# A two-layer graph attention kernel: low parts of the first two batches' heads 1 to 3 made by GpSimd

### What is the reference?

```python
def gat_layer(x, mask, W, a_src, a_dst, bias, concat):
    xl = (x @ W).reshape(B, N, H, F)              # layer 1: H=4, F=128; layer 2: H=1, F=256
    asrc = einsum('bnhf,hf->bnh', xl, a_src)
    adst = einsum('bnhf,hf->bnh', xl, a_dst)
    e = leaky_relu(asrc[:, :, None, :] + adst[:, None, :, :], 0.2)
    e = where(mask[..., None], e, -1e9)
    attn = softmax(e, axis=1)
    out = einsum('bsdh,bshf->bdhf', attn, xl)     # heads side by side, or their mean
    return out + bias
mask = (adj > 0) | eye(N)
h = elu(gat_layer(x, mask, W1, ..., concat=True))
h = gat_layer(h, mask, W2, ..., concat=False)
return layernorm(x + h)                           # x (8, 1024, 256) f32, adj (8, 1024, 1024) i32
```

### What does the change do?

GpSimd makes the low parts of heads 1 to 3 of batches 0 and 1 in two operations each: it scales the unscaled feature tile into the buffer `y`, then subtracts the high part. VectorE keeps head 0. For batch 1, ScalarE makes the high parts head by head (four tiles of a head in each of 8 slots) where it made four heads of a tile in each. TensorE waits for each head's low parts, the copy of batch 2's features waits for batch 1's, and the first loads of residuals into `y` wait until GpSimd is done with it.

```diff
@@ semaphores and predicates
-    L_FIRST_LOW = (None, None, tuple(range(1, T + 1)), tuple(L - 1 for L in L_PROJ1))
+            first_scaled = sem("first_scaled")
+            def by_heads(b):
+                return split and first(b, 2)
+            def first_parts(b, q):
+                return (b * (H - 1) + q) * T
             def low1_slot(i, n):
-                return S1 - 1 + max(0, n - 2) if first(i, 0) else S1 + n
+                return S1 + n
@@ sync: load_residual
                     hold(sp, out_stored[d % XR], 16 * (2 * b + d // XR + 1))
+                    if split and first(b, 1):
+                        sp.wait_ge(first_lo, first_parts(2, 0))
@@ tensor: aggregate1
-                    if split and first(i, 1) and u >= 1 and 0 in blocks:
-                        pe.wait_ge(first_lo, u * T)
+                    if by_heads(i) and u >= 1 and 0 in blocks:
+                        pe.wait_ge(first_lo, first_parts(i, u))
@@ scalar: copy_raw1
-                    if split and first(b, 2) and not first(b, 1):
-                        act.wait_ge(first_lo, (H - 2) * T + n + 1)
+                    if split and first(b, 3) and not first(b, 1):
+                        act.wait_ge(first_lo, first_parts(b - 1, H - 2) + n + 1)
@@ scalar: finish_first becomes finish_by_heads
-                def finish_first(q):
+                def finish_by_heads(b, q, tiles):
-                    if q == 0:
-                        act.wait_ge(E1_ready, 1)
-                        act.wait_ge(v1_raw, T)
+                    if q == 0 and 0 in tiles:
+                        act.wait_ge(E1_ready, b + 1)
+                        act.wait_ge(v1_raw, (b + 1) * T)
+                        if b >= 1:
+                            act.wait_ge(agg1_done, b * S1)
                         nc.scalar.mul(v1s[:, :, :, 0, F], E1[:], VSCALE)
-                    for n in range(T):
+                    for n in tiles:
                         nc.scalar.activation(v1s[:, n, q, 0, 0:F], raw1[:, n, q * F:(q + 1) * F], ACT.Copy,
                                              scale=E1[:, n, q:q + 1]).then_inc(first_hi if q else v1_hi, 1)
@@ scalar: body
                         if split and first(i, 0) and L == v1_slot(i, 0):
                             for q in range(H):
-                                finish_first(q)
+                                finish_by_heads(0, q, range(T))
                         for n in range(T):
-                            if nxt and not (split and first(i, 0)) and L == v1_slot(i, n):
+                            if by_heads(i + 1) and l1 and L == v1_slot(i, n):
+                                finish_by_heads(i + 1, n // 2, range(n % 2 * GB, n % 2 * GB + GB))
+                            elif nxt and not (split and first(i, 0)) and L == v1_slot(i, n):
                                 finish_v1(i + 1, n, l1)
@@ gpsimd
+                def scale_by_heads(b, k):
+                    q, n = divmod(k + T, T)
+                    pool.wait_ge(first_hi, first_parts(b, 0) + k + 1)
+                    if b * (H - 1) * T + k >= XR:
+                        pool.wait_ge(first_lo, first_parts(b, 0) + k - XR + 1)
+                    nc.gpsimd.tensor_scalar(y[:, k % XR, 0:F], raw1[:, n, q * F:(q + 1) * F], E1[:, n, q:q + 1], None,
+                                            ALU.mult).then_inc(first_scaled, 1)
+                def low_part_by_heads(b, k):
+                    q, n = divmod(k + T, T)
+                    pool.wait_ge(first_scaled, first_parts(b, 0) + k + 1)
+                    nc.gpsimd.tensor_tensor(v1s[:, n, q, 1, 0:F], y[:, k % XR, 0:F], v1s[:, n, q, 0, 0:F],
+                                            ALU.subtract).then_inc(first_lo, 1)
+                def low_parts_by_heads(b):
+                    parts = (H - 1) * T
+                    for k in range(parts + 1):
+                        if k < parts:
+                            scale_by_heads(b, k)
+                        if k >= 1:
+                            low_part_by_heads(b, k - 1)
                 def body(i, par):
+                    if by_heads(i + 1):
+                        low_parts_by_heads(i + 1)
                     for L in range(SLOTS + 1):
@@ vector: low_part1
-                    if not in_place(b):
-                        for q in range(H):
-                            last = nc.vector.scalar_tensor_tensor(out=v1s[:, n, q, 1, 0:F], in0=raw1[:, n, q * F:(q + 1) * F],
-                                                                  scalar=E1[:, n, q:q + 1], in1=v1s[:, n, q, 0, 0:F],
-                                                                  op0=ALU.mult, op1=ALU.subtract)
-                        last.then_inc(v1_lo, 1)
+                    if by_heads(b):
+                        nc.vector.scalar_tensor_tensor(out=v1s[:, n, 0, 1, 0:F], in0=raw1[:, n, 0:F],
+                                                       scalar=E1[:, n, 0:1], in1=v1s[:, n, 0, 0, 0:F],
+                                                       op0=ALU.mult, op1=ALU.subtract).then_inc(v1_lo, 1)
                         return
@@ vector: low_part_first (a function of one such operation for tile n, head q of batch 0) is removed; body
-                            if split and nxt and not first(i, 0) and L == low1_slot(i, n):
+                            if split and nxt and L == low1_slot(i, n):
                                 low_part1(n, i + 1)
-                        if split and first(i, 0) and S1 <= L < SLOTS:
-                            low_part_first(L - S1, 0)
-                        if split and first(i, 0) and L == SLOTS:
-                            for n in range(T):
-                                low_part_first(n, 1)
-                        if split and first(i, 1) and l1:
-                            for q in range(2, H):
-                                if L in L_FIRST_LOW[q]:
-                                    low_part_first(L_FIRST_LOW[q].index(L), q)
```

More of the change, by code:

```diff
@@ L1359, in low_part1 @@
                                             v1s[:, n, :, 0, 0:F], ALU.subtract).then_inc(v1_lo, 1)
[L1361 to L1369, removed]
                 def low_part2(n, i):
```

### What does the profiler show before the change?

The page is one execution under the profiler, slowest core; times in us unless marked ns, Lnnn a source line. Parts: engine busy times, 40 slices in busy tenths (PEclk is TensorE's granted clock), DMA queues, the critical chain, the costliest instruction groups (busy, mean ns, idle before and its releaser), DMA issues.

```text
span 832.3 us, 24481 instructions
## 1 busy us (share of the span) xinstructions
PE 784.3 (94%) x9337; PEld 718.0 (86%) x9337; DVE 712.3 (86%) x1587; ACT 545.4 (66%) x1666; POOL 167.2 (20%) x235
## 2 busy tenths in 40 slices
PE   7779988999999999999999999999999999999995
PEld 6568967998899988999899988899889998998884
DVE  4699878799988999799988998889988998997395
ACT  4767882877758676777858677576857767554331
POOL 0000000021610046010630126101450116211231
PEclk9799999999999999999999999999999999999998
DMA  8226341335235233444233352352433341240011
GB/s 272 102 83 173 111 70 51 91 128 174 70 110 155 105 126 83 116 142 147 83 92 98 120 179 73 111 172 82 126 90 97 122 159 53 86 126 2 14 39 56
DMA packets 75470, 89.27 MB, mean 107 GB/s; under 512 B 35984, under 2 KB 62288, under 8 KB 75344
## 3 DMA queue, kind: packets, MB, share of 16 engines
q1 hardware_dynamic: 75344, 87.62, 34.9%
HBM read 71.70 MB, written 8.55 MB: 96 GB/s over the span
## 4 chain that ended last, share of the span: by engine, by line
PE 57%; DVE 24%; issue 6%; ACT 5%; DMA 4%; POOL 3%; SPq 0%; POOLq 0%; DVEq 0%; ACTq 0%
PE acc L726 12%; PE acc L728 12%; PE acc L727 12%; PE pair_ps L668 10%; DVE p L1158 8%; PE pair_ps L656 7%; DVE p L1167 5%; PE htr_ps L664 2%; DVE v L1377 2%; DVE hT L1180 2%; ACT z L863 1%; POOL rstd L1086 1%; DMA y<-in_x_dram 1%; DVE v L1353 1%; DVE rden L1172 1%
## 5 line engine op out<-in xcount | busy, mean ns | idle before, releaser
L726 PE MATMUL acc<-v,p 128*128 128x129 f16 (+1 forms) x2528 | 497.2, 231 | 8.6 <-DVE v L1353 3.8
L728 PE MATMUL acc<-v,p 128*128 128x129 f16 (+1 forms) x2528 | 496.7, 230 | 0.0
L727 PE MATMUL acc<-v,p 128*128 128x129 f16 (+1 forms) x2528 | 496.5, 230 | 0.0
L1158 DVE SCALAR_TENSOR_TENSOR p<-G,ug,mask 128x1024 f32<-128x1024 f32 x248 | 317.6, 1281 | 4.1 <-DMA G<-g_rows 4.1
L726 PEld LDWEIGHTS acc<-v,p 128*128 128x128 f16 x2528 | 249.6, 99 | 18.6 <-DVE v L1367 5.6
L727 PEld LDWEIGHTS acc<-v,p 128*128 128x128 f16 x2528 | 248.5, 98 | 13.9
L728 PEld LDWEIGHTS acc<-v,p 128*128 128x128 f16 x2528 | 247.0, 98 | 6.6
L1093 POOL TENSOR_TENSOR y<-y,bias 128x256 f32<-128x256 f32 x48 | 47.2, 988 | 388.8 <-DMA y<-in_x_dram 388.3
L668 PE MATMUL pair_ps<-w,hT 128*128 128x258 f32 x512 | 121.7, 382 | 3.6 <-ACT raw L1006 2.0
L852 ACT ACTIVATE z<-acc,rden 128x128 f32<-128x128 f32 x256 | 89.5, 368 | 45.7 <-DVE rden L1172 44.1
L668 PEld LDWEIGHTS pair_ps<-w,hT 128*128 128x128 f32 x512 | 92.6, 190 | 17.6 <-DVE hT L1180 2.8
(11 more groups left out here) (171 smaller groups left out, 972.8 us busy)
## 6 DMA issues: line engine op xcount, KB each, us to landing
adj<-in_adj_dram SPq DMA_DIRECT2D x64, 512.0 KB, 5.1
G<-g_rows SPq DMA_DIRECT2D x38, 512.0 KB, 4.1
x_t<-in_x_dram SPq DMA_DIRECT2D x64, 128.0 KB, 3.8
y<-in_x_dram SPq DMA_DIRECT2D x48, 128.0 KB, 4.0
out_dram<-y SPq DMA_DIRECT2D x48, 128.0 KB, 1.7
raw<-in_x_dram SPq DMA_DIRECT2D x16, 128.0 KB, 3.5
out_dram<-raw SPq DMA_DIRECT2D x16, 128.0 KB, 1.8
xT<-x_parts SPq DMA_TRANSPOSE x56, 2.6
```

Source lines behind the costliest of these rows:

```text
L726: nc.tensor.matmul(dst, p_hi, v_lo, start=(s == 0), stop=False)
L727: nc.tensor.matmul(dst, p_hi, v_hi, start=False, stop=False)
L728: return nc.tensor.matmul(dst, p_lo, v_hi, start=False, stop=(s == T - 1))
L1158: nc.vector.scalar_tensor_tensor(out=p[:, (par + u) % 2, s, :], in0=pair_ps[:] if in_psum else G1[:, u % 2, :], scalar=ug1[:, par, 0, s * ...
```

### What were the times without the change?

| | |
|---|---|
| median of 3 runs | 835.25 us (833.25 to 836.79) |
| profiled execution: its time, its span | 834.44 us, 832.3 us |
| TensorE matmuls, busy | 784.3 us, 94% |
| VectorE, busy | 712.3 us, 86% |
| ScalarE, busy | 545.4 us, 66% |
| GpSimd, busy | 167.2 us, 20% |

### What happened to the run time?

The kernel now needs 1.1% more time.

The changed kernel takes 843.93 us (842.25 to 844.25), the kernel before 834.99 us beside it: a ratio of 1.0107, 95% interval 1.0095 to 1.0118, so 8.9 us are lost where a gain of 7.0 us was forecast (828.3 us against the 835.25 us known then). The profiled execution has a span of 840.4 us, before 832.3 us.

What follows compares the result with a forecast made beforehand. VectorE was taken to bound the kernel in 33 to 47 and 113 to 132 us, TensorE later. 835.25 - 3 - 4.5 = 827.75 us; with half a microsecond of waiting for GpSimd, 828.3 us, range 824.5 to 834.5.

Steps and rivals of the forecast that it cites:

- VectorE bounds the two stretches and TensorE has slack: In 33 to 47 us VectorE is busy 14.00 us, TensorE 8.97; in 113 to 132 us 19.00 against 12.90.
- 3 us from batch 0 and 4.5 us from batch 1: Gains from low parts leaving VectorE: 3 us in batch 0; 4.5 us in batch 1, mostly TensorE's two 1.90 us waits.
- The copy of the next features would be wanted at about 130.5 us, and GpSimd would begin at about 116 us: Batch 1: GpSimd begins at about 116 us; the next features' copy, at 136.25 us before, is wanted at about 130.5 us.
- A part costs GpSimd 0.9 us, so the seventeenth is there at 131 us: Batch 1: two operations of an estimated 0.45 us per low part; 17 parts from 116 us end at 131 us.
- Batch 0's 24 parts last from about 38 to 60 us, in time: Batch 0: GpSimd makes 24 low parts from about 38 to 60 us, in time.
- it just about fits: Batch 1: the seventeenth part at 131 us just about meets the next features' copy, wanted at about 130.5 us.
- The rival named in the prediction: GpSimd takes 1.6 us a part; seventeenth at 143 us, ScalarE then TensorE stand about 12 us, 839 us; slower by over 0.5%: 0.11.

### Why was the prediction wrong?

The main cause: beside VectorE's weights operations, which read two inputs from SBUF, GpSimd was held off, and a low part took it 2.3 us there and 1.61 us on average in batch 1, where 0.9 us was forecast. So ScalarE's copy of the next batch's first features stood 17.1 us for the seventeenth part, and TensorE 12.2 us behind it; in batch 0 the same stand was 4.5 and 4.0 us. That took the whole gain (8.1 us, measured with the stands nearly gone) and 8.9 us more: 843.93 us instead of 828.3 us, outside the range of 824.5 to 834.5 us.

Point by point:

- **VectorE bounds the two stretches and TensorE has slack: right.** In 113 to 132 us TensorE did 142 matmuls with the change against 74 before, in 33 to 47 us 109 against 96. TensorE began batch 1's head 0 in one piece at 127.5 us, where it had stood twice for 1.90 us, until 131.55 us.
- **3 us from batch 0 and 4.5 us from batch 1: about right in sum, once nothing stands; the split was not measured.** With three heads' weights read from PSUM and batch 2's projections in later slots the changed kernel took 827.11 us beside 835.24 us, 8.1 us less.
- **The copy of the next features would be wanted at about 130.5 us, and GpSimd would begin at about 116 us: right within 1.2 us.** The projection ahead of the copy ended at 129.05 + 1.49 = 130.5 us, and GpSimd began at 117.2 us.
- **A part costs GpSimd 0.9 us, so the seventeenth is there at 131 us: this step failed.** It was scaled from a row in which a 256-column addition took 0.72 us. With nothing against it the part is not far off: 0.60 us for the scaling and 0.43 us for the subtraction, 0.97 us from part to part. But beside VectorE's weights, which read both the spread row and the mask from SBUF, the same two operations took up to 2.14 and 1.51 us. Eight parts took 2.3 us each, until VectorE stood at 135 us, and the nine behind them 0.98 us each. The seventeenth part landed at 144.6 us.
- **Batch 0's 24 parts last from about 38 to 60 us, in time: this failed by the same price.** They lasted from 35.6 to 74.2 us; the seventeenth landed at 65.7 us, and ScalarE's copy had been waiting for it for 4.5 us.
- **The step behind it, "it just about fits", had no margin.** Even 0.97 us a part from 117.2 us gives 133.7 us, 3 us after the copy was wanted. Such a chain needed a price for GpSimd beside the weights operation. The row used for it, at 209.71 us, stood beside VectorE operations with at most one tensor input in SBUF. The trace of the kernel before held the other price too: beside a weights operation the same addition took 1.75 us, where its median is 0.73 us.

```profile
702.20 1.75 POOL L1093 TENSOR_TENSOR y<-y,bias 128x256 f32<-128x256 f32 x1 [1.58 <-DMA y<-in_x_dram]
...
702.09 1.28 DVE L1158 SCALAR_TENSOR_TENSOR p<-G,ug,mask 128x1024 f32<-128x1024 f32 x1
```

- **The rival named in the prediction is what happened.** It had 1.6 us a part, the seventeenth at 143 us, a stand of 12 us and 839 us; it came with 1.61 us, 144.6 us, 12.2 us on TensorE. Some of that is luck: 1.6 us was no price that GpSimd had anywhere, but came out as the average of 2.3 and 0.98 us, the second of which it had only because the others stood. The rival also left out batch 0's stand of 4.0 us and TensorE's slow projection behind each stand (2.76 us where 1.49 us was usual), which more than cover what lies between 839 and 843.93 us. A kernel slower by over 0.5% was given a chance of 0.11.

That the slowness is VectorE's two inputs in SBUF, and not GpSimd's own or other traffic, was shown by moving one of the inputs, with one point left open. With the weights of three heads read from PSUM and nothing else changed, VectorE's operation lasted 1.26 us as before, GpSimd's part fell to about 1.0 us just there and stayed slow where the weights still read both inputs from SBUF, and the time fell from 843.93 to 834.75 us; the same edit in the kernel before gave 835.36 us, no change. The open point: the input moved was the larger one, and that the number of inputs decides, and not the bytes, rests on one short row, in which a VectorE operation with one float32 input in SBUF left GpSimd's addition at its median of 0.73 us. The Trainium skill states a rule for this in "SBUF — State Buffer", section "Who interferes with whom": a VectorE instruction with two SBUF inputs contends with a GpSimd instruction that reads SBUF, since its second input comes through the shared read interface, and one with at most one SBUF input, outside the two-port modes, does not. By that rule both new GpSimd operations meet each weights operation; the traces agree, with 0.60 us beside weights that read PSUM and the mask, against 1.57 to 2.14 us for the scaling where it began inside one that reads two inputs from SBUF.

That the loss reaches the end through the copy was shown from the other side. With batch 2's projections moved to later slots, the copy's wait fell from 17.1 to 9.3 us and the time to 838.78 us; the same move in the kernel before changed nothing (834.59 us). TensorE's wait fell from 12.2 to 6.5 us. The move did not bring all back, because VectorE, no longer standing, held GpSimd off for longer: the seventeenth part came at 152.6 us. With both edits the copy's wait was 1.4 us and the time 827.11 us. With batch 0's parts alone on GpSimd the time was 836.81 us, so about 2 of the 8.9 us are batch 0's and about 7 batch 1's.

### What carries over to other kernels?

Work taken from VectorE to GpSimd to relieve VectorE runs exactly while VectorE is full, so price it from rows in which GpSimd ran beside the very operation that fills VectorE, and look at where that operation's inputs lie; here the price was 2.3 us where 0.98 us is the undisturbed one. Then follow the buffer and not only the result: the low parts themselves were in time for TensorE, which waited for none of GpSimd's between 33 and 180 us, and the loss came through the buffer they read from, which an engine that works in order had to overwrite. A stand can hide contention, since the engines that stand leave the way free; asking for the copy later gave back 5 us of the 12 us that TensorE had waited, because GpSimd then got slower.

### What did the runs show of the hardware?

- GpSimd's scaling of 128x128 float32 by a column took 0.60 us, its subtraction on a tile of the same size 0.43 us: the operation with one tensor input was the slower one. The 256-column addition in the kernel before had a median of 0.73 us.
- The hold works both ways, unevenly. Beside GpSimd's low parts, VectorE's weights took up to 1.39 us instead of 1.27 us and its 128-column low part up to 0.52 us instead of 0.34 us, while GpSimd's operations of 0.60 and 0.43 us took up to 2.14 and 1.51 us. In these rows the operation that begins second is the one held: GpSimd's scaling begun at 48.90 us, inside a weights operation that ended at 50.00 us, ended at 50.47 us; and VectorE's 512-column subtraction, 0.68 us by itself, took 1.16 us when it began 0.1 us into GpSimd's addition (214.39 us of the kernel before). VectorE's operation is the long one here, so GpSimd loses more.
